# A two-layer transformer kernel: first loads regrouped and reissued, and the first units of its attention loop reordered

## The chip, the cores and the metric

The kernel runs on all 8 cores of one Trainium2 chip, each core on its own part of the batch, with no exchange between them. The metric is the device time of the slowest core, in microseconds (us). The median of three runs before the change is 124.17 us (124.1 to 125.98).

## The reference, cut to what matters

Sixteen rows (sequences) of 256 tokens with 128 features pass through four sublayers. Each is a layer norm, a modulation from a condition vector, the sublayer itself, and a gated addition to the residual:

```python
mod = (silu(c) @ wmod)                      # shift, scale, gate for each of two sublayers of a layer
h = layernorm(x) * (1 + scale) + shift
x = x + gate * sublayer(h)                  # |gate| is kept at 0.25 or more
# sublayer 0 (SCAN):   g = sigmoid(h @ Wg + bg); H_t = (1-g)*H_{t-1} + g*h_t; out = H @ Wout.T + bout
# sublayer 1 (CHOOSE): logits = (h @ m1) @ m2 + mb; argmax over 64 in each of 8 groups;
#                      out = relu(h . w1[choice]) * w2[choice], summed over the groups, + b2
# sublayer 2 (ATTEND): 16 heads of 64, rotary embedding, causal softmax, output projection
# sublayer 3 (GELU):   out = gelu((h @ U1) @ V1 + b1) @ U2 @ V2 + b2
```

## The kernel before, in words

Each core has two rows of 256 tokens, row 0 and row 1 (`ROWS` = 2, `NT` = 2 tiles of 128 tokens for each). Everything stays in SBUF, matrix products go to eight PSUM banks, and each engine has one instruction list, written out by hand in the order in which it runs; semaphores tie the lists together. The order of the work is that of the lists: there is no scheduler.

**The beginning.** SP (L268 to L292) issues the loads of x row 0, the first part of `wmod`, x row 1, `m1T`, `m2_bias`, then, as `load_modulation` says, the later parts of `wmod` between the other weights, and last the attention weights, the rotary table, the causal mask and `woT`. ACT issues at its start `cT` (the conditions), `wg` and `bg` (L708 to L710), and after its first sigmoids `bout` and `bias` (L717, L718). POOL issues `ident` and `woutT` (L621, L622). `ident` is the identity matrix by which PE transposes (`to_d_major`, L881). While nothing has arrived PE runs nine products with a constant tile (`keep_warm`, L876). Then it multiplies the modulation (L860, which waits for `silu`), waits for `ident`, and transposes the normalised row 0, whose result DVE modulates (L337) for the gate of the scan (`find_z`, L899). ACT's two sigmoids of the scan (L728, L731) use `bg` and `minus_bg`; the latter is made on POOL (L626), which waits for both `wg` and `bg` on one semaphore.

**The entry of the attention loop.** Attention works in 16 units of two heads (`u` = 0 to 15, eight to a row). Of a unit:

- `project(u)` on PE (L1063) makes queries and keys in bank 0 (bank 2 for u = 1).
- DVE turns them: `rotate_swap` (L462), `rotate_cos` (L465); POOL multiplies with the sines and adds (`times_sine` L650, `add_turned` L659). For u = 0 the addition is DVE's (L472).
- `scores(u)` on PE (L1079) writes head h to bank `SCORE_BANKS[h % 3]`, that is 2, 1, 3, 2, ...
- `row_max(h)` on DVE (L481, L483), `exps(h)` on ACT (L792, L794), `invert(u)` on DVE (L492, L494).
- `turn(u)` on PE transposes the probabilities (L1091) and the inverted sums (L1094), ACT takes them out (L785), `weigh(u)` (L1111) multiplies with the values, `scale_heads(u)` on DVE (L510) scales, `project_out(u)` (L1137) adds to the output in bank 7.

The values of heads 0 to 7 of row 0 come from `first_v(0)` and `first_v(1)` on PE (L1049, 128x512), which ACT copies out in `first_v_out` (L811). They use the banks `FIRST_V_BANKS = (6, 3)`. Bank 3 is also the bank of the scores of head 2, so PE waits before `scores(1)` until both copies are done. Further values are made in slots of the loop (L1049, 128x256, and L806).

PE's list at the entry is `find_first(1)` (L948, which ACT copies out of banks 3 and 4 in L742), `first_v(0)`, `scores(0)`, `first_v(1)`, `project(3)`, the wait, `scores(1)`, then the output product of CHOOSE for row 1, `feed_out(1)` (L957), and the loop over the units: `turn(u)`, `project(u+4)`, `scores(u+2)`, `weigh(u)`, a slot (`fill_slot`), `project_out(u-1)`. ACT's list there is copy of values 0, `exps(0)`, `exps(1)`, copy of values 1. DVE's has between `row_max(3)` and the loop the step of row 1 out of CHOOSE (L346, L304), and then the statistics of row 1 for ATTEND (`next_stats`, L311 to L322), its negated mean (L535) and the gates of ATTEND (`find_gate`, L368). POOL makes the shift of row 1 before `times_sine(4)`, and ACT normalises row 1 (L823) at `u` = 1 of its loop. The transposition of row 1 for attention is in the slot of `u` = 2 (`TURN_SLOT`), and row 1's first projection at `project(8)`.

## Time and profile before

| | us |
|---|---|
| time, median of 3 runs | 124.17 |
| time of the profiled execution | 124.14 |
| its span, slowest core (core 0), first to last instruction | 122.3 |
| spans of the eight cores | 120.8 to 122.3 |
| busy on core 0: PE / DVE / ACT / POOL | 113.3 / 88.0 / 69.9 / 64.3 |

The span is the part of the time that the profile shows, 1.84 us less than the time of the same execution. PE has most of the chain of waits that ended last, 78% of it. PE, DVE, ACT and POOL are engines with instructions of their own, SP only issues DMAs; "SPq", "ACTq" and "POOLq" are the instruction queues of these engines that issue them.

### The profile page before, as it was taken

To read this page: it belongs to the slowest core of one execution; us is meant where nothing else is said; L and a number is where in the kernel's file an instruction comes from. 1 tells how busy PE (TensorE), PEld (TensorE's weight loads), DVE (VectorE), ACT (ScalarE), POOL (GpSimd) and SP (SyncE) were. 2 spreads that over 40 slices of the span, in tenths; PEclk is the share of its full clock that TensorE was granted. 3 is DMA by queue.
4 is the path that set the end of the run, shared out by engine and by line. 5 is a ranking of instruction groups with operands and counts; after the bars stand their busy time and mean duration, and the time that the engine had idled before them with its cause. 6 is when DMAs were issued, how large, how long until landed. Compare 5 with 4: busy or idle time off the path is not lost.

```text
span 122.3 us, 2509 instructions; the slowest of 8 cores (120.8 to 122.3 us)
## 1 busy us (share of the span) xinstructions
PE 113.3 (93%) x761; PEld 84.0 (69%) x762; DVE 88.0 (72%) x350; ACT 69.9 (57%) x218; POOL 64.3 (53%) x68
## 2 busy tenths in 40 slices
PE   5989989998999699799999999999999998999892
PEld 1575668583784396586787787687687676688891
DVE  6556779666699969887779669869769697566411
ACT  3224281662236646956965875775685694994350
POOL 4227270543347975697497867397488682000400
PEclk9999999999999999999999999999999999999999
DMA  2699995000000000000000000000000000000011
GB/s 68 144 280 278 344 365 166 0 5 0 0 0 0 3 0 5 0 3 3 0 0 5 0 0 0 5 0 3 3 0 0 5 0 0 0 0 8 0 43 43
DMA packets 3885, 5.44 MB, mean 44 GB/s; under 512 B 1150, under 2 KB 2815, under 8 KB 3872
## 3 DMA queue, kind: packets, MB, share of 16 engines
q1 hardware_dynamic: 3086, 4.95, 12.7%
q0 software_dynamic: 64, 0.13, 0.7%
q10 hardware_dynamic: 722, 0.20, 0.7%
q8 instruction: 6, 0.10, 0.3%
q14 instruction: 7, 0.06, 0.2%
HBM read 5.02 MB, written 0.26 MB: 43 GB/s over the span
## 4 chain that ended last, share of the span: by engine, by line
PE 78%; DVE 8%; DMA 4%; ACT 4%; issue 3%; POOL 1%; DVEq 0%; ACTq 0%; POOLq 0%
PE bank L1063 10%; PE bank L1111 10%; PE bank L1079 9%; PE bank L1091 8%; PE bank L1049 6%; PE bank L1137 6%; DMA ident<-in_ident_dram 4%; PE bank L957 3%; PE bank L1094 3%; PE bank L933 3%; PE bank L881 3%; PE bank L1041 2%; PE bank L869 2%; PE bank L918 2%; PE bank L928 2%
## 5 line engine op out<-in xcount | busy, mean ns | idle before, releaser
L650 POOL TENSOR_TENSOR rope_b<-rope_s,rope_tab 128x512 f32<-128x512 f32 x16 | 20.3, 1271 | 16.5 <-DVE rope_s L462 14.7
L659 POOL TENSOR_TENSOR qk<-rope_a,rope_b 128x512 f32<-128x512 f32 x15 | 19.1, 1276 | 1.2
L597 POOL TENSOR_TENSOR rstd<-var_eps,minus_half 128x2 f32<-128x2 f32 x8 | 6.1, 761 | 23.7 <-DVE var_eps L322 23.6
L785 ACT ACTIVATE turned<-bank 128x512 f32<-128x512 f32 x31 | 16.8, 595 | 2.0 <-PE bank L1094 1.8
L1063 PE MATMUL bank<-hT,w_attn 128*128 128x256 f32 x64 | 16.5, 381 | 0.0
L1079 PE MATMUL bank<-qk 64*128 64x128 f32 (+1 forms) x128 | 14.8, 350 | 1.2 <-ACT val L811 1.2
L794 ACT ACTIVATE probs<-bank,nmax 128x256 f32<-128x256 f32 x32 | 15.4, 481 | 0.0
L483 DVE CUSTOM_DVE_ANT_0 bank<-bank,causal 128x256 f32<-128x256 f32 x32 | 14.9, 465 | 0.0
L1111 PE MATMUL bank<-turned,val 128*64 128x256 f32 (+1 forms) x128 | 13.7, 337 | 0.5 <-ACT turned L785 0.5
L792 ACT ACTIVATE probs<-bank,nmax 128x128 f32<-128x128 f32 x32 | 11.8, 369 | 3.1 <-DVE nmax L483 3.1
L1111 PEld LDWEIGHTS bank<-turned,val 128*64 128x64 f32 x128 | 8.0, 136 | 7.5 <-issue 5.2
L1091 PE MATMUL bank<-ident,probs 128*128 128x128 f32 x96 | 13.1, 273 | 0.0
L1079 PEld LDWEIGHTS bank<-qk 64*128 64x128 f32 x128 | 8.4, 186 | 6.7 <-issue 3.8
L806 ACT ACTIVATE val<-bank 128x256 f32<-128x256 f32 x12 | 4.6, 383 | 14.5 <-PE bank L1049 14.5
L1063 PEld LDWEIGHTS bank<-hT,w_attn 128*128 128x128 f32 x64 | 11.1, 190 | 1.5 <-issue 0.5
L462 DVE STREAM_SHUFFLE rope_s<-bank 128x512 f32<-128x512 f32 x16 | 11.7, 728 | 0.0
L1091 PEld LDWEIGHTS bank<-ident,probs 128*128 128x128 f32 x96 | 11.0, 141 | 0.1
L481 DVE CUSTOM_DVE_ANT_0 bank<-bank,causal 128x128 f32<-128x128 f32 x32 | 9.5, 296 | 2.1 <-PE bank L1079 1.9
L465 DVE TENSOR_TENSOR rope_a<-bank,rope_tab 128x512 f32<-128x512 f32 x16 | 10.8, 673 | 0.0
L1049 PE MATMUL bank<-w_attn,hT 128*128 128x256 f32 (+1 forms) x28 | 10.5, 458 | 0.0
L462 DVE LOAD_MASK_SELECT rope_s<-bank x16 | 0.2, 14 | 11.4 <-PE bank L1063 11.2
L510 DVE TENSOR_TENSOR oT<-bank,turned 128x256 f32<-128x256 f32 x16 | 6.7, 419 | 0.8 <-PE bank L1111 0.8
(121 smaller groups left out, 224.6 us busy)
## 6 DMA issues: line engine op xcount, KB each, us to landing
w_attn<-in_w_attn_dram SPq DMA_DIRECT2D x3, 512.0 KB, 5.8
wmod<-in_wmod_dram SPq DMA_DIRECT2D x4, 192.0 KB, 5.8
w<-in_w_dram SPq DMA_DIRECT2D x2, 256.0 KB, 6.0
rope_tab<-in_rope_dram SPq DMA_DIRECT2D x1, 512.0 KB, 7.2
woT<-in_woT_dram SPq DMA_DIRECT2D x1, 512.0 KB, 8.8
x<-in_x_dram SPq DMA_DIRECT2D x2, 128.0 KB, 4.1
m_bias<-in_m_bias_dram SPq DMA_DIRECT2D x1, 130.0 KB
bias<-in_bias_dram ACTq DMA_DIRECT2D x1, 128.0 KB, 6.1
```

Of the source, the lines that this page charges most:

```text
L462: dve.stream_shuffle(rope_s[:, u % 2, :], project_bank(u)[:, :], SWAP).then_inc(swapped, 1)
L483: dve.tensor_tensor_reduce(s[:, P:3 * P], s[:, P:3 * P], causal[:, :], -1.0, FAR, ALU.add, ALU.min, nmax[:, h % 4, 1:2]).then_inc(nmax_don ...
L650: pool.tensor_tensor(rope_b[:, u % 2, :], rope_s[:, u % 2, :], rope_tab[:, 2:4, :].rearrange("p a t -> p (a t)"), ALU.mult)\
L659: pool.tensor_tensor(qk[:, u % QK_DEPTH, :], rope_a[:, u % 2, :], rope_b[:, u % 2, :], ALU.add)\
L785: act.activation(turned[:, h % 4, :], turn_bank(u, side)[:, :], ACT.Copy).then_inc(turned_out, 1)
L792: act.activation(probs[:, h % 4, 0:P], s[:, 0:P], ACT.Exp, bias=nmax[:, h % 4, 0:1], scale=-1.0, accum_out=rsum[:, h % 4, 0:1])
L794: act.activation(probs[:, h % 4, P:3 * P], s[:, P:3 * P], ACT.Exp, bias=nmax[:, h % 4, 1:2], scale=-1.0, accum_out=rsum[:, h % 4, 1:2]).th ...
L1049: return pe.matmul(psum, hT[:, r, tok], w_attn[:, 2, cols], start=True, stop=True)
L1063: last = pe.matmul(project_bank(u)[:, i * T:(i + 1) * T], w_attn[:, i, cols], hT[:, r, :], start=True, stop=True)
L1079: last = pe.matmul(score_bank(h)[:, at], pair[:, queries], pair[:, keys], start=True, stop=True)
L1091: pe.transpose(turn_bank(u, side)[:, cols], probs[:, h % 4, cols], ident[:, :])
L1111: last = pe.matmul(weigh_bank(u)[side, kt * P:T], val[:, t, kt, head * DH:(head + 1) * DH], turned[:, h % 4, 2 * kt * P:(2 + kt) * P], sta ...
```

## The change

In the beginning:

- The conditions, `wg` and `bg` (the latter repeated on all partitions) come as one tensor `small` of 128x6 numbers by one DMA, the first of ACT. `cT`, `wg` and `bg` are views of it, and the waits for `s_wg` become waits for `s_c` or go.
- `ident` is issued by ACT instead of POOL, right behind `small`. `woutT` alone stays on POOL.
- `bout` follows as ACT's third DMA, behind a wait for its cleared tile; `bias` goes to SP's list, behind the fourth part of `wmod`.

In the entry of the attention loop:

- PE runs `scores(0)` ahead of `first_v(0)`, and `scores(1)` ahead of the wait for the copied values; `first_v(1)` uses bank 4 instead of 3.
- ACT's list becomes `exps(0)`, copy of values 0, `exps(1)`, copy of values 1.
- On DVE the statistics and the negated mean of row 1 move behind unit `u` = 0 of the loop, the gates of ATTEND behind `u` = 1.
- POOL makes the shift of row 1 at `u` = 5 instead of 4, ACT normalises row 1 at `u` = 2 instead of 1.

```diff
--- before.py
+++ after.py
@@ -29,7 +29,7 @@
 GATE_FLOOR = 0.25
 RANK_MASK = 64
 FAR = 3e38
-FIRST_V_BANKS = (6, 3)
+FIRST_V_BANKS = (6, 4)
 FEED_Y = (1, 7)
 HIDDEN_BANKS = ((6, 7), (5, 7))
 SWAP = [(i + 16) % 32 for i in range(32)]
@@ -77,7 +77,10 @@
         rope_tab = sb("rope_tab", [P, 4, T])
         filler = sb("filler", [P, 512], BF16)
         minus_half = sb("minus_half", [P, NT])
-        cT = sb("cT", [P, 2, ROWS])
+        small = sb("small", [P, 2 * ROWS + 2])
+        cT = small[:, 0:2 * ROWS].rearrange("p (n r) -> p n r", n=2)
+        wg = small[:, 2 * ROWS:2 * ROWS + 1]
+        bg = small[:, 2 * ROWS + 1:2 * ROWS + 2]
         silu = sb("silu", [P, 2, ROWS])
         silu_gate = sb("silu_gate", [P, 2, ROWS])
         wmod = sb("wmod", [P, 2, 6 * D])
@@ -86,8 +89,6 @@
         gate_sign = sb("gate_sign", [P, 4, ROWS, D])
         gate_size = sb("gate_size", [P, 4, ROWS, D])
         gate = sb("gate", [P, 4, ROWS, D])
-        wg = sb("wg", [P, 1])
-        bg = sb("bg", [P, 1])
         minus_bg = sb("minus_bg", [P, 1])
         woutT = sb("woutT", [P, D])
         bout = sb("bout", [P, D])
@@ -159,7 +160,6 @@
         s_x = by_row("x_loaded")
         s_mod = [sem(f"modulation_weights_loaded_{i}") for i in range(4)]
         s_ident = sem("identity_loaded")
-        s_wg = sem("scan_gate_loaded")
         s_bias = sem("output_biases_loaded")
         s_scan_w = sem("scan_output_weight_loaded")
         s_scan_b = sem("scan_output_bias_loaded")
@@ -176,6 +176,7 @@
         filler_set = sem("filler_set")
         consts_set = sem("constants_set")
         cleared = sem("unused_rows_cleared")
+        bout_cleared = sem("scan_bias_tile_cleared")
         silu_gated = sem("silu_sigmoid")
         silu_done = sem("silu")
         mod_ps = sem("modulations_in_psum")
@@ -282,6 +283,7 @@
                 sp.dma_start(full(dst), a[name]).then_inc(s_choose_w, 16)
             load_modulation(ATTEND)
             load_modulation(GELU)
+            sp.dma_start(bias[:, :, :], a["bias"].to_broadcast([P, 2, D])).then_inc(s_bias, 16)
             sp.dma_start(full(w2), a["w2"]).then_inc(s_w2, 16)
             for dst, name in ((u1T, "u1T"), (v1, "v1"), (u2T, "u2T"), (v2, "v2"), (b1, "b1")):
                 sp.dma_start(full(dst), a[name]).then_inc(s_rank_w, 16)
@@ -406,7 +408,7 @@
             dve.memset(filler[:, :], 1.0).then_inc(filler_set, 1)
             dve.memset(minus_half[:, :], -0.5)
             dve.memset(ones[:, :], 0.0)
-            dve.memset(bout[:, :], 0.0)
+            dve.memset(bout[:, :], 0.0).then_inc(bout_cleared, 1)
             dve.memset(m1T[RANK_MASK:, :], 0.0)
             dve.memset(hm[RANK_MASK:, :], 0.0)
             dve.memset(m2_bias[RANK_MASK:, :], 0.0).then_inc(cleared, 1)
@@ -531,10 +533,6 @@
             apply_gate(CHOOSE, 1, bank[FEED_Y[1]][:, 0:T])
             add_step(dve, CHOOSE, 1)
             row_max(3)
-            next_stats(CHOOSE, 1)
-            dve.tensor_scalar(minus_mean[:, :], mean_var[:, ATTEND, NT:2 * NT, 0], -1.0, None, ALU.mult)\
-               .then_inc(negated, 1)
-            find_gate(ATTEND)
             for u in range(UNITS - 1):
                 if u >= 1:
                     scale_heads(u - 1)
@@ -550,6 +548,12 @@
                 invert(u + 1)
                 if u < UNITS - 3:
                     row_max(2 * u + 5)
+                if u == 0:
+                    next_stats(CHOOSE, 1)
+                    dve.tensor_scalar(minus_mean[:, :], mean_var[:, ATTEND, NT:2 * NT, 0], -1.0, None, ALU.mult)\
+                       .then_inc(negated, 1)
+                if u == 1:
+                    find_gate(ATTEND)
                 if u == 6:
                     find_gate(GELU)
                 if u == UNITS - 5:
@@ -618,11 +622,10 @@
                                    bias_gated[:, BIASED.index(n), r, :].unsqueeze(1).to_broadcast([P, NT, D]), ALU.add)\
                     .then_inc(each["biased"][r], 1)
 
-            pool.dma_start(full(ident), a["ident"]).then_inc(s_ident, 16)
             pool.dma_start(full(woutT), a["woutT"]).then_inc(s_scan_w, 16)
             pool.wait_ge(consts_set, 1)
             find_rstd(SCAN, 0)
-            pool.wait_ge(s_wg, 32)
+            pool.wait_ge(s_c, 16)
             pool.tensor_scalar(minus_bg[:, :], bg[:, :], -1.0, 0.0, ALU.mult, ALU.add).then_inc(bg_turned, 1)
             gate_sign_of(SCAN)
             find_rstd(SCAN, 1)
@@ -667,7 +670,7 @@
 
             pool.wait_ge(s_attn_c, 32)
             for u in range(UNITS):
-                if u == 4:
+                if u == 5:
                     find_rstd(ATTEND, 1)
                     pool.wait_ge(negated, 1)
                     pool.wait_ge(each["rstd"][1], nth("rstd", ATTEND))
@@ -705,17 +708,15 @@
 
         @block.scalar
         def _(act):
-            act.dma_start(full(cT), a["cT"]).then_inc(s_c, 16)
-            act.dma_start(full(wg), a["wg"]).then_inc(s_wg, 16)
-            act.dma_start(bg[:, :], a["bg"].to_broadcast([P, 1])).then_inc(s_wg, 16)
+            act.dma_start(full(small), a["small"]).then_inc(s_c, 16)
+            act.dma_start(full(ident), a["ident"]).then_inc(s_ident, 16)
+            act.wait_ge(bout_cleared, 1)
+            act.dma_start(bout[RANK_MASK:RANK_MASK + 1, :], a["bout"]).then_inc(s_scan_b, 16)
 
             act.wait_ge(consts_set, 1)
             act.activation(unused[:, :], minus_half[:, 0:1], ACT.Sigmoid)
             act.wait_ge(s_c, 16)
             act.activation(silu_gate[:, :, :], cT[:, :, :], ACT.Sigmoid).then_inc(silu_gated, 1)
-            act.wait_ge(cleared, 1)
-            act.dma_start(bout[RANK_MASK:RANK_MASK + 1, :], a["bout"]).then_inc(s_scan_b, 16)
-            act.dma_start(bias[:, :, :], a["bias"].to_broadcast([P, 2, D])).then_inc(s_bias, 16)
 
             def copy_gates(n, b, at):
                 act.wait_ge(gate_ps, n + 1 if n <= CHOOSE else 4)
@@ -811,12 +812,11 @@
                 act.activation(val[:, 0, j, 0:2 * V_COLS], bank[FIRST_V_BANKS[j]][:, :], ACT.Copy)\
                    .then_inc(L[ATTEND]["v"][0], 1)
 
-            first_v_out(0)
             for h in range(2):
                 exps(h)
-            first_v_out(1)
+                first_v_out(h)
             for u in range(UNITS):
-                if u == 1:
+                if u == 2:
                     act.wait_ge(each["rstd"][1], nth("rstd", ATTEND))
                     act.wait_ge(shifted, 1)
                     for j in range(NT):
@@ -968,7 +968,6 @@
                                          start=True, stop=True)
                 last.then_inc(uv_ps, 1)
 
-            pe.wait_ge(s_wg, 32)
             find_z(0)
             pe.wait_ge(consts_set, 1)
             pe.wait_ge(s_scan_b, 16)
@@ -1155,13 +1154,13 @@
 
             find_first(1, (3, 4))
             pe.wait_ge(s_attn_w[2], 16)
+            scores(0)
             first_v(0)
-            scores(0)
             pe.wait_ge(L[CHOOSE]["picked"][1], 2)
             first_v(1)
             project(3)
+            scores(1)
             pe.wait_ge(L[ATTEND]["v"][0], 2)
-            scores(1)
             pe.wait_ge(L[CHOOSE]["hid"][1], 2)
             for half in range(2):
                 feed_out(1, half)
@@ -1222,8 +1221,6 @@
     wq, wk, wv = i["L1_attn_wq"], i["L1_attn_wk"], i["L1_attn_wv"]
     shared = {
         "wmod": np.stack([i["L0_wmod"], i["L1_wmod"]], axis=1),
-        "wg": i["L0_attn_Wg"].reshape(D, 1),
-        "bg": i["L0_attn_bg"].reshape(1, 1),
         "woutT": i["L0_attn_Wout"].T,
         "bias": np.stack([i["L0_ffn_b2"], i["L1_ffn_b2"]]).reshape(1, 2, D),
         "bout": i["L0_attn_bout"].reshape(1, D),
@@ -1247,7 +1244,8 @@
         rows = slice(c * ROWS, (c + 1) * ROWS)
         own = {
             "x": i["L0_attn_x"][rows].reshape(TILES, P, D).transpose(1, 0, 2),
-            "cT": np.stack([i["L0_c"][rows].T, i["L1_c"][rows].T], axis=1),
+            "small": np.concatenate([i["L0_c"][rows].T, i["L1_c"][rows].T, i["L0_attn_Wg"].reshape(D, 1),
+                                     np.broadcast_to(i["L0_attn_bg"].reshape(1, 1), (D, 1))], axis=1),
         }
         per_core.append({**shared, **{f"in_{k}_dram": np.ascontiguousarray(v) for k, v in own.items()}})
     nc = bacc.Bacc("TRN2", target_bir_lowering=False)
```

ACT's list at its start, before. In these rows "DMA" is a load that the engine issues and `unused` a tile that only serves to load the function table early:

```order
L708 DMA cT<-in_cT_dram 128x4
L709 DMA wg<-in_wg_dram 128x1
L710 DMA bg<-in_bg_dram 128x1
L713 ACT_TABLE_LOAD
L713 ACTIVATE unused<-minus_half 128x1
L715 ACTIVATE silu_gate<-cT 128x4
```

The same place now:

```order
L711 DMA small<-in_small_dram 128x6
L712 DMA ident<-in_ident_dram 128x128
L714 DMA bout<-in_bout_dram 1x128
L717 ACT_TABLE_LOAD
L717 ACTIVATE unused<-minus_half 128x1
L719 ACTIVATE silu_gate<-small 128x4
```

There are still three issues ahead of the table load; the second is now the identity, and the load of `bout`, which had followed the sigmoids, is the third.

PE's list at the entry of the attention loop, before; L1049 is a `first_v`, L1079 the four products of a `scores`, L1063 a `project`:

```order
L948 MATMUL bank4<-hitsT,first_bf 128x256 x2
L1049 MATMUL bank6<-w_attn,hT 128x512
L1079 MATMUL bank2<-qk 128x128
L1079 MATMUL bank1<-qk 128x128
L1079 MATMUL bank2<-qk 128x256
L1079 MATMUL bank1<-qk 128x256
L1049 MATMUL bank3<-w_attn,hT 128x512
L1063 MATMUL bank0<-hT,w_attn 128x256 x2
L1079 MATMUL bank3<-qk 128x128
```

The same place now:

```order
L948 MATMUL bank4<-hitsT,first_bf 128x256 x2
L1078 MATMUL bank2<-qk 128x128
L1078 MATMUL bank1<-qk 128x128
L1078 MATMUL bank2<-qk 128x256
L1078 MATMUL bank1<-qk 128x256
L1048 MATMUL bank6<-w_attn,hT 128x512
L1048 MATMUL bank4<-w_attn,hT 128x512
L1062 MATMUL bank0<-hT,w_attn 128x256 x2
L1078 MATMUL bank3<-qk 128x128
```

The scores of unit 0 have passed the first values, and the second values no longer write the bank that the last row's scores need.

DVE's list from the end of `row_max(3)` on, before:

```order
L311 BN_STATS stats<-x 128x6 x2
L318 BN_AGGR mean_var<-stats 128x2 x2
L322 TENSOR_SCALAR var_eps<-mean_var 128x2
L535 TENSOR_SCALAR minus_mean<-mean_var 128x2
L368 SCALAR_TENSOR_TENSOR gate<-gate_size,gate_sign 128x256
L462 STREAM_SHUFFLE rope_s<-bank 128x512
L465 TENSOR_TENSOR rope_a<-bank,rope_tab 128x512
L481 ISA bank,nmax<-bank,causal 128x128
L481 ISA nmax 128x1
L483 ISA bank,nmax<-bank,causal 128x256
L483 ISA nmax 128x1
L492 RECIPROCAL inv<-rsum 128x4
```

The list now, from the inversion of unit 1 on; the turning of unit 4 and `row_max(4)` stand right ahead of these rows, directly behind `row_max(3)`:

```order
L494 RECIPROCAL inv<-rsum 128x4
L496 STREAM_SHUFFLE inv_wide<-inv 128x256
L483 ISA bank,nmax<-bank,causal 128x128
L483 ISA nmax 128x1
L485 ISA bank,nmax<-bank,causal 128x256
L485 ISA nmax 128x1
L313 BN_STATS stats<-x 128x6 x2
L320 BN_AGGR mean_var<-stats 128x2 x2
L324 TENSOR_SCALAR var_eps<-mean_var 128x2
L553 TENSOR_SCALAR minus_mean<-mean_var 128x2
L512 TENSOR_TENSOR oT<-bank,turned 128x256
L464 STREAM_SHUFFLE rope_s<-bank 128x512
```

The statistics have moved from ahead of the turning of unit 4 to behind `row_max(5)`, ahead of the scaling of unit 0's heads; the gates have moved one unit further.

## Rows read from the trace of the kernel before

**Rows 1.** Spans of the cores: the slowest and the fastest.
```profile
core 0: 122.3 us, clock 1.000
...
core 4: 120.8 us, clock 1.000
```

**Rows 2.** Chain that ended last, core 0, the beginning: start us, us, what.
```profile
1.24 5.36 DMA ident<-in_ident_dram
...
8.19 0.43 PE bank L876
...
11.17 0.22 PE bank L876
...
16.89 1.98 PE bank L918 x4
```

**Rows 3.** Timeline, core 0, the beginning: start us, us, engine, line, operation.
```profile
5.26 0.85 PE L860 MATMUL bank<-silu,wmod 128*128 128x2 f32 x4
5.47 0.60 DVE L329 TENSOR_SCALAR xn<-x,mean_var,rstd 128x128 f32<-128x128 f32 x2 [0.84 <-POOL rstd L597]
```

**Rows 4.** DMA issues, core 0: size, and us from issue to landing.
```profile
ident<-in_ident_dram POOLq DMA_DIRECT2D x1, 64.0 KB, 5.4
...
wg<-in_wg_dram ACTq DMA_DIRECT2D x1, 0.5 KB, 3.4
bg<-in_bg_dram ACTq DMA_DIRECT2D x1, 0.5 KB, 5.5
```

**Rows 5.** Chain that ended last, core 2, the beginning.
```profile
1.24 4.95 DMA ident<-in_ident_dram
...
16.48 1.98 PE bank L918 x4
```

**Rows 6.** Chain that ended last, core 1: a late part of wmod.
```profile
5.17 9.28 DMA wmod<-in_wmod_dram
```

**Rows 7.** Timeline, core 0, POOL: first use of `bias`.
```profile
23.46 0.72 POOL L610 TENSOR_TENSOR bias_gated<-gate,bias 128x256 f32<-128x256 f32 x1
```

**Rows 8.** Chain that ended last, core 0, entry of the attention loop.
```profile
36.97 0.86 PE bank L1049 x2
37.83 0.88 PE bank L1079 x8
...
39.50 0.46 ACT probs L792 x2
...
41.22 0.49 ACT val L811
...
42.69 2.00 PE bank L957 x16
...
46.31 0.35 DVE stats L311 x2
...
47.11 0.16 DVE gate L368
...
47.45 0.72 DVE rope_s L462 x2
...
49.96 0.44 PE bank L1094 x2
50.40 0.87 PE bank L1063 x4
...
53.55 0.44 PE bank L1137 x4
...
54.87 0.86 PE bank L1063 x4
```

**Rows 9.** Timeline, core 0, DVE ahead of the first scores.
```profile
36.50 0.68 DVE L472 TENSOR_TENSOR qk<-rope_a,rope_b 128x512 f32<-128x512 f32 x1
...
37.96 0.67 DVE L465 TENSOR_TENSOR rope_a<-bank,rope_tab 128x512 f32<-128x512 f32 x1
```

**Rows 10.** Waits, core 0, 36 to 54 us: us in total, times, longest.
```profile
PE bank L1079 <- ACT val L811: 1.2, 1, 1.2
```

## The prediction, as put on record before the run

> **What bounds the kernel now.** I read the spans of all cores first. The time is that of the slowest core, core 0, and the fastest is 1.5 us shorter [rows 1], although all run the same program; so the cores differ in something that is settled early. Then I read the chain of waits that ended last, in order of time. From about 50 us to the tail it is PE without a gap, in units of 4.47 us (54.87 less 50.40, one `project` to the next [rows 8]), and neither part of the change touches that stretch. What can change is how early PE reaches it. Two stretches ahead of it hold something other than PE.
>
> The first is the beginning. The chain starts with the load of `ident`, issued at 1.24 and landed at 6.60 [rows 2]. The timeline shows that PE could have gone on earlier: the modulation products end at 6.11 and the normalised tile at 6.07 [rows 3].
>
> The second is the entry of the attention loop. PE's `scores(1)` waits 1.2 us for ACT's second copy of values [rows 10]; before it lie in the chain the first maximum, two heads of exponentials and that copy, 39.50 to 41.71 [rows 8]. And PE waits for unit 1's inverted sums, which follow on DVE behind the statistics, the gates and the turning of unit 4, until 49.96 [rows 8].
>
> **The beginning, part by part.** ACT still issues three DMAs before its table load. `ident` takes the place of `wg`, issued at about 1.2 us. The row of `wg` says 3.4 us to landing, that of `bg`, the next on the same queue, 5.5 us [rows 4]. So `ident` lands between 1.2 + 3.4 = 4.6 and 1.2 + 5.5 = 6.7 us. It is larger than both, 64 KB instead of 0.5, and must be there by 6.11. I take the side of `wg`, whose place it has, and allow 5 to 6 us. The transposes then start at 6.15 instead of 6.65: 0.5 us on core 0. With the other end nothing is gained; a load of x that is held up by `ident` beside it could cost as much as 0.3, since DVE's statistics wait for it.
>
> The Trainium skill speaks against a large gain here: "DMA: Bandwidth & Descriptors", section on issuing engines not being separate DMA queues, says that loads started by different engines run on the same 16 DMA engines and that another issuer saves only time on its sequencer. By that rule `ident` would come hardly earlier, and the sum would be about 122.7 us. The trace shows the two 64 KB and 0.5 KB loads 2 us apart, but no large one in ACT's second place, so it doesn't decide.
>
> That half us counts only as far as core 0 stays the slowest. Core 2 reached the first logits (L918) at 16.48, core 0 at 16.89; core 2 got `ident` at 6.19 and gains 0.1 at most [rows 2, 5]. After the change they stand at 16.39 and 16.4. So the slowest core gains 0.5.
>
> The rest of this part I cost at nothing. `minus_bg` gets its input 2 us earlier, but the gate's product on PE comes later than it. `bias` moves behind the fourth part of `wmod`; POOL first uses it at 23.46 [rows 7], over 10 us after the issue, so POOL is hidden, and its 128 KB no longer run beside the weights of the beginning. That can help core 1, whose chain holds a part of `wmod` that took 9.28 us [rows 6]; it isn't the slowest. SP's later issues each start one issue (some 0.45 us) later; the weights of attention are all there well before use. `woutT` on POOL moves up. `bout` is issued earlier; its wait is for a memset that is done by the time ACT comes to it, and if it weren't, the table load behind it would be late, and `silu` with it.
>
> **The entry, step by step, at the old times.** DVE has the turned queries of unit 0 at 36.50 + 0.68 = 37.18 [rows 9]. `scores(0)` now starts at 37.23 and with 0.88 ends at 38.11; the two products of values at 0.86 each end at 39.83 [rows 8], `project(3)` (0.87) at 40.70 and `scores(1)` at 41.6. Its bank 3 is free and its wait for values is gone; PE saves the 1.2 us there. But the wait for both copies now stands directly behind, ahead of `feed_out(1)`. When are the copies done? DVE turns until 38.63 [rows 9], so the first maximum comes 0.15 earlier at best and the exponentials start at 39.35 instead of 39.50. Two heads take 41.22 - 39.50 = 1.72 us, a copy 0.49 [rows 8], and both copies are now inside or behind: 39.35 + 1.72 + 2 x 0.49 = 42.05. So `feed_out(1)` starts at 42.10 instead of 42.69. Of 1.2 us saved 0.6 stays; PE idles again for 0.5 us.
>
> `feed_out` takes 2.00 and ends at 44.10. From there to the end of `project_out(0)` is two units of work less one `project_out`: 2 x 4.47 - 0.44 = 8.50 us [rows 8]. Before it took from 44.69 to 53.99, 9.30 us; the difference is the wait for the inverted sums. Is it gone? DVE's new order turns unit 4 as soon as PE has projected it. PE does `turn(0)` (0.88) and `project(4)` (0.87), so at 45.85; DVE starts at 45.92. From that start to the use of the inverted sums lay 49.96 - 47.45 = 2.51 us [rows 8], so they are usable at 48.43. PE wants them when it has done all of unit 0 without `project_out` (4.03) and six transposes (0.66): 44.10 + 4.69 = 48.79. There are 0.36 us in hand. Next on DVE are a maximum (some 0.6, about half of the 1.1 us that the 2.51 leave beside the two turning instructions), statistics and mean (47.11 - 46.31 = 0.80) and the scaling of unit 0 (about 0.4): 50.25, where `weigh(1)` wants it at about 50.75. That is hidden too, with 0.5 in hand. The gates, a unit later, delay nothing that PE wants; POOL gates `woT` with them only after unit 5. Row 1's normalisation has from 49.9 to the slot of unit 2, past 55 us.
>
> So `project_out(0)` ends at 44.10 + 8.50 = 52.60 instead of 53.99: 1.39 us. Bounds: at least the 0.6 of `feed_out`, at most both waits entirely, 1.2 + 0.8 = 2.0, less the new one of `scores(0)` for the queries (0.26), some 1.7.
>
> **Sum.** 0.5 + 1.39 = 1.89 us off the profiled execution's 124.14, which is within 0.03 of the median of the runs: 122.25, and I say 122.3. From unit 2 on every list has its old order and PE has no wait, so what is gained stays. A measurement of this kernel tells about 2% from no change, that is 2.5 us; the forecast is 1.5%.
>
> **Rivals.**
> 1. *The identity comes no earlier* (the third place's 5.5 us). For it: `bg`, far smaller, needed that. Against: it is second. Only the entry counts: 124.14 - 1.39 = 122.75.
> 2. *The wait on DVE moves instead of going.* There are 0.36 us in hand at the inverted sums. If DVE's list is later than that by 0.8, PE gains only at `feed_out`: 124.14 - 0.5 - 0.6 = 123.0. Against it: DVE is free when `project(4)` ends.
> 3. *PE's clock rises earlier on the late cores.* The same 128x512 product takes 0.43 us at 8.19 and 0.22 at 11.17 on core 0 [rows 2], its two levels of 1.2 and 2.4 GHz, though the granted clock reads 1.00 throughout. Ahead of the rise PE had nine warming products, the gap for `ident`, and dense work after it. That gap goes. The fastest core is 1.5 us shorter, 0.5 of it `ident`'s; if the rise came early on every core, 1.0 more: 121.25. Against: core 2, with hardly a gap, was late too. The Trainium skill, "TensorE: Matmul & The Clock Gate", part 1, says that the monitor behind the clock runs freely, so that the point of the rise differs from run to run whatever the kernel; that would leave some core late each time and no gain here.
> 4. *Slower: the clock rises later.* With PE's early work placed otherwise, the lower level could last past 11.2. Each us of it doubles PE's work and costs up to half a us, so from 3.8 us on (a rise at 15) the whole gain is eaten. If it lasted to the first logits at 16.89: 5.7/2 = 2.85 lost, 124.14 - 1.89 + 2.85 = 125.1. Nothing in the eight cores shows a rise so late.
>
> **How the numbers follow.** Forecast 0.60, rival 1 0.15, rival 2 0.10, rival 3 0.12, rival 4 0.03. The range goes from rival 3 (121.3, a little above its full price) to both of rivals 1 and 2 in part (123.2). Faster by over 2% is under 121.7: rival 3 and a little of the forecast, 0.13. Slower by over 2% needs 126.6: 0.01. The rest, 0.86, is within.
>
> **What would show it.** Right: no wait for `ident` in any core, transposes at 6.1 to 6.2; PE's wait for ACT's copy directly ahead of L957 at some 0.5 us, not ahead of `scores(1)`; no wait at L1093 for the inverted sums; `project_out(0)` ending 1.4 us earlier against the first logits. Wrong: L1093 or `weigh(1)` waits for DVE, a core waits for x longer than before, or the spacing of units is not 4.47 us.

## The result, and the profile after

The changed kernel takes 122.57 us (median of 5 runs, 121.94 to 123.23). The kernel before takes 124.17 us (median of 5, 123.93 to 126.16). The ratio of the two is 0.986 with a 95% interval of 0.9829 to 0.9892: faster by 1.4%, some 1.7 us. The forecast was 122.3. The profiled execution took 122.11 us, 2.03 less than the profiled one of before. Executions over 1.5% longer than the fastest of their kernel, most of them with a core at a lower granted clock (0.97 or 0.99 instead of 1.00), are left out of the ratios, and of the medians and counts given below for the experiments.

The spans of the cores, after; 0.6 us lie between the fastest and the slowest, where there had been 1.5 [rows 1]:

```profile
core 2: 120.2 us, clock 0.998
core 3: 120.3 us, clock 1.000
...
core 5: 119.7 us, clock 1.000
```

The chain that ended last, after, core 3 (start us, us, what), at the beginning and at the entry of the attention loop:

```profile
5.47 0.64 PE bank L860 x4
6.11 0.53 PE bank L881 x2
...
15.64 1.98 PE bank L918 x4
...
40.26 0.49 ACT val L812
...
40.80 2.06 PE bank L957 x16
...
42.96 0.43 DVE step L348
...
43.42 0.04 DVE x L306
43.46 1.03 issue
...
47.16 0.45 DVE inv_wide L496 x2
...
47.65 0.44 PE bank L1093 x2
...
51.24 0.44 PE bank L1136 x4
```

Read it against [rows 2, 3, 8]. No load stands in the chain any more: the transposes follow the modulation products at 6.11 (by the timeline they start at 5.92 to 6.26 over the cores). The first logits start at 15.64; over the eight cores that is 15.33 to 15.74, where the latest had been 16.89. That is 1.15 us off the latest core. From the first logits to `project_out(0)` (L1136) it is 51.24 - 15.64 = 35.60 us. Before it was 53.55 - 16.89 = 36.66 [rows 2, 8]; so 1.06 are gained. The part up to L957 gave 0.64 of it: 42.69 - 16.89 = 25.80 before, 40.80 - 15.64 = 25.16 after.

Two things in the chain are not as forecast. Ahead of L957 stands the copy of values, but PE idled little for it. And ahead of L1093 the chain still runs through DVE: the wait for the inverted sums has shrunk, not gone. PE's waits of this stretch, after, core 3 (us in total, times, longest):

```profile
PEld bank L957 <- ACT val L812: 0.6, 1, 0.6
...
PEld bank L1093 <- DVE inv_wide L496: 0.4, 1, 0.4
...
PE bank L957 <- ACT val L812: 0.2, 1, 0.2
```

Where DVE is late is the piece "issue" of 1.03 us behind the addition to row 1 of x, in which DVE waits for nothing that the chain can name. The timeline of the same core shows the two engines that work there (start us, us, engine, line, operation):

```profile
42.96 0.42 DVE L348 TENSOR_TENSOR step<-bank,gate 128x256 f32<-128x256 f32 x1 [0.16 <-PE bank L957]
43.02 1.27 POOL L662 TENSOR_TENSOR qk<-rope_a,rope_b 128x512 f32<-128x512 f32 x1
43.42 1.15 DVE L306 TENSOR_TENSOR x<-x,step 128x256 f32<-128x256 f32 x1
...
47.29 1.27 POOL L662 TENSOR_TENSOR qk<-rope_a,rope_b 128x512 f32<-128x512 f32 x1
...
48.09 0.48 DVE L313 BATCH_NORM_STATS2 stats<-x 128x6 f32<-128x128 f32 x2
```

The same two instructions in the kernel before, core 0:

```profile
43.98 1.27 POOL L659 TENSOR_TENSOR qk<-rope_a,rope_b 128x512 f32<-128x512 f32 x1
...
45.23 0.42 DVE L304 TENSOR_TENSOR x<-x,step 128x256 f32<-128x256 f32 x1
```

The addition took 0.42 us when POOL's ended at 45.25, as it began. Now it starts 0.40 into POOL's and takes 1.15; it ends 0.28 after POOL's end at 44.29. It is 1.15 or 1.16 on all eight cores. Not every DVE instruction beside POOL's addition is slow: the one that makes the step (L348) reads PSUM and `gate` in SBUF and takes 0.42, and the statistics (L313), with one operand in SBUF, take 0.48 as before. What is held up is an instruction with both operands in SBUF. The Trainium skill, "SBUF — State Buffer", section "Who interferes with whom", says that a DVE instruction with two SBUF inputs contends with a GpSimd (POOL) instruction that reads SBUF, and that with at most one, outside DVE's two-port modes, it doesn't. The trace agrees on both counts: 1.15 us with two, 0.42 and 0.48 with one.

The loads of the beginning, after, core 0 (size, us from issue to landing):

```profile
bias<-in_bias_dram SPq DMA_DIRECT2D x1, 128.0 KB, 7.9
...
ident<-in_ident_dram ACTq DMA_DIRECT2D x1, 64.0 KB, 3.7
...
small<-in_small_dram ACTq DMA_DIRECT2D x1, 3.0 KB, 3.0
```

Over the cores `ident` lands 2.9 to 4.3 us after its issue; on core 0 it had been 5.4 [rows 4]. No core waits for `ident`, `small` or a part of `wmod`. Two wait 0.3 and 0.4 us for x.

### The profile page after: what moved, and what is told of

Same layout as the page of the kernel before. It is cut to its first block, busy times and chain, and to the rows that moved or that the text cites. A ratio compares the mean times of both kernels' runs of the same rounds, so it can differ in the third digit from the quotient of the medians.

```text
span 120.3 us, 2508 instructions; the slowest of 8 cores (119.7 to 120.3 us)
## 1 busy us (share of the span) xinstructions
PE 112.3 (93%) x762; PEld 83.0 (69%) x762; DVE 88.6 (74%) x350; ACT 69.9 (58%) x218; POOL 63.8 (53%) x67
## 4 chain that ended last, share of the span: by engine, by line
PE 76%; DVE 12%; ACT 4%; issue 4%; POOL 1%; DVEq 0%; ACTq 0%
PE bank L1110 10%; PE bank L1062 9%; PE bank L1078 8%; PE bank L1090 8%; PE bank L1136 6%; PE bank L1048 6%; PE bank L876 4%; PE bank L957 3%; PE bank L1093 3%; PE bank L881 3%; PE bank L933 2%; PE bank L1040 2%; DVE rope_s L464 2%; DVE rope_a L467 2%; PE bank L918 2%
## 5 line engine op out<-in xcount | busy, mean ns | idle before, releaser
L1062 PE MATMUL bank<-hT,w_attn 128*128 128x256 f32 x64 | 16.5, 381 | 0.0
```

The costliest lines, as they stand in the source:

```text
L1062: last = pe.matmul(project_bank(u)[:, i * T:(i + 1) * T], w_attn[:, i, cols], hT[:, r, :], start=True, stop=True)
```

## The experiments

Ten kernels ran, in three sets (`e1` to `e4`, `e6` to `e9`, `e10` and `e11`). Each set has its own runs of the kernel before, and ratios are to those. "Late core" is used below for one whose first logits start at 16.5 us or later in a profile. For runs without a trace it is one whose span is at least 0.9 us over the second-shortest of its execution, and the second-shortest itself is called the undisturbed core.

### The halves apart

`e1_start_only` is the changed kernel with the entry of before; `e2_entry_only` is the kernel before with the entry of after. The diff of the first:

```diff
-FIRST_V_BANKS = (6, 4)
+FIRST_V_BANKS = (6, 3)
...
+            next_stats(CHOOSE, 1)
+            dve.tensor_scalar(minus_mean[:, :], mean_var[:, ATTEND, NT:2 * NT, 0], -1.0, None, ALU.mult)\
+               .then_inc(negated, 1)
+            find_gate(ATTEND)
...
-            scores(0)
             first_v(0)
+            scores(0)
...
-            scores(1)
             pe.wait_ge(L[ATTEND]["v"][0], 2)
+            scores(1)
```

> Only the loads of the beginning are changed, the entry is that of before. If the two parts simply add, as the forecast has it, this gains what the first logits come earlier: the first logits on PE (L918) start at 15.3 to 15.8 us on every core instead of 15.4 to 16.9, and the time is 0.5 to 1.1 us under before (ratio 0.991 to 0.996). The entry keeps its 36.66 us from the first logits to project_out(0). Rival: the beginning is hidden by the entry's waits; then the ratio is 1.000.

> Only the entry is changed, the loads are those of before. From the first logits to project_out(0) it takes 35.6 us as in the changed kernel instead of 36.66, so 1.06 us less on every core, ratio 0.991 to 0.992. DVE's addition of row 1's step (L304) takes 1.15 us instead of 0.42, since the place in the entry decides that and not the loads. First logits spread over the cores by a us or more, as before. Rival: the entry gains its forecast 1.39 where the loads are the old ones, and L304 takes 0.42.

Measured: the beginning alone 123.67 us, ratio 0.9944 (0.9908 to 0.9979), some 0.7 us. The entry alone 123.21 us (three runs), ratio 0.9879 (0.981 to 0.9949). On the undisturbed core (median over the runs) the spans are 121.1 before, 120.85 with the beginning, 119.9 with the entry, 119.7 to 119.8 with both. So the entry gives 1.1 to 1.2 us to every core, and the beginning some 0.2; what more the slowest core gains comes from cores that are less often late.

In `e1_start_only` the addition to x takes 0.42 us, in `e2_entry_only` 1.14 to 1.16: the held-up addition belongs to the entry. And in the profile of `e1_start_only` three cores (0, 2, 6) were late, first logits at 16.63 to 16.74, although PE waited for no load on them; the expectation of 15.3 to 15.8 on every core missed. So the clean beginning of the changed kernel's own profile was in part luck. Of `e2_entry_only`, waits of core 3:

```profile
POOL minus_bg L628 <- DMA bg<-in_bg_dram: 2.2, 1, 2.2
...
PE bank L882 <- DMA ident<-in_ident_dram: 0.5, 1, 0.5
```

### The held-up addition

`e3_max_first` lets row 1's maximum pass the addition on DVE, so that less of it lies beside POOL's:

```diff
-            add_step(dve, CHOOSE, 1)
             row_max(3)
+            add_step(dve, CHOOSE, 1)
```

> The changed kernel with row_max(3) ahead of DVE's addition of row 1's step (L306). Theory: an addition of two SBUF tiles on DVE cannot run while POOL's addition of queries runs (43.02 to 44.29 us in the changed kernel), and ends 0.28 after it. Then row_max(3), which reads PSUM, runs beside POOL and takes its usual 0.6, the addition behind it starts at about 44.0 and takes 0.6 to 0.7 instead of 1.15, and the inverted sums of unit 1 come 0.3 to 0.4 earlier: PE waits at most 0.1 at L1093, the stretch from first logits to project_out(0) is 35.2 to 35.35 instead of 35.6, ratio to before 0.983 to 0.984. Rival: the 1.15 us come from a late operand (the gated bias or the step); then it still ends late wherever it stands, and PE's wait stays or the stretch stays 35.6.

Measured: 122.69 us, ratio 0.9848 (0.9812 to 0.9885). The addition, core 5:

```profile
43.13 1.27 POOL L662 TENSOR_TENSOR qk<-rope_a,rope_b 128x512 f32<-128x512 f32 x1
...
44.01 0.68 DVE L306 TENSOR_TENSOR x<-x,step 128x256 f32<-128x256 f32 x1
```

It ends 0.28 to 0.29 us after POOL's end here too, though it starts later: 0.68 to 0.70 us now. PE's wait at L1093 is gone, and by the first product in the timeline the stretch from the first logits to `project_out(0)` is 35.10 us, against 35.44 after and 36.50 before. The median doesn't show it: three cores of its profile reached the first logits only at 16.55 to 17.07.

Order and contention are both changed there. `e9_step_psum` keeps the order of the changed kernel and only writes the step to the free half of its PSUM bank instead of SBUF, so that the addition reads one operand there:

```diff
-            apply_gate(CHOOSE, 1, bank[FEED_Y[1]][:, 0:T])
-            add_step(dve, CHOOSE, 1)
+            step_ps = bank[FEED_Y[1]][:, T:2 * T].rearrange("p (j d) -> p j d", j=NT)
...
+            dve.tensor_tensor(step_ps, bank[FEED_Y[1]][:, 0:T].rearrange("p (j d) -> p j d", j=NT),
+                              gate[:, CHOOSE, 1, :].unsqueeze(1).to_broadcast([P, NT, D]), ALU.mult)\
...
+            dve.tensor_tensor(row_tiles(1), row_tiles(1), step_ps, ALU.add).then_inc(each["x"][1], 1)
```

> The changed kernel in its own order; only the step of row 1 out of CHOOSE is written to the free half of PSUM bank 7 instead of SBUF, so that DVE's addition x + step reads one operand from SBUF and one from PSUM. If the 1.15 us come from two SBUF operands beside POOL's addition, it now takes 0.4 to 0.6 although it stands at the same place and POOL's addition runs beside it, and PE's wait for the inverted sums goes: 31.7 us from the first logits to L1093 as in the run with row_max(3) first, instead of 32.0. If the place or an operand that comes late made it, it takes 1.15 again.

Measured: 122.39 us, ratio 0.9868 (0.984 to 0.9895). The addition, core 3:

```profile
43.26 1.28 POOL L669 TENSOR_TENSOR qk<-rope_a,rope_b 128x512 f32<-128x512 f32 x1
43.67 0.42 DVE L541 TENSOR_TENSOR x<-x,bank 128x256 f32<-128x256 f32 x1
```

It starts 0.41 into POOL's, as in the changed kernel, and takes 0.42 us on all eight cores. The stretch is 35.10 to 35.12, and no wait is left at the inverted sums. This settles the cause: only where an operand lay was changed, and it took away 0.73 of the 1.15 us.

### The wait ahead of feed_out(1)

`e6_feed_first` is `e3_max_first` with PE's wait for the copied values, which `feed_out(1)` doesn't need, behind it:

```diff
             scores(1)
-            pe.wait_ge(L[ATTEND]["v"][0], 2)
             pe.wait_ge(L[CHOOSE]["hid"][1], 2)
             for half in range(2):
                 feed_out(1, half)
+            pe.wait_ge(L[ATTEND]["v"][0], 2)
```

> The changed kernel with row_max(3) ahead of DVE's addition, and PE's wait for the two copied values behind feed_out(1) instead of ahead of it. PE's last idle time there, 0.2 us ahead of L957, goes; the product needs only what DVE picked, ready 0.8 us earlier. First logits to the start of L957 25.0 us instead of 25.16, to project_out(0) about 34.9 by the timeline instead of 35.09, ratio 0.983. Rival: DVE's exponent-side work (inverted sums of unit 0, turning of unit 3) holds PE instead at L1093, then nothing is gained on the run with row_max(3) first (35.09).

Measured: 122.16 us, ratio 0.9847 (0.9822 to 0.9873). The stretch is 34.82, 0.27 under `e3_max_first`. The chain of core 3 shows PE going from `scores(1)` to L957 without a gap:

```profile
39.54 0.86 PE bank L1078 x8
40.40 1.98 PE bank L957 x16
42.38 0.66 PE bank L1090 x6
```

So 0.2 to 0.3 us was all that this wait cost. The addition starts earlier again and took 0.96 to 0.98, which nothing waits for here.

### The identity's queue

`e4_ident_pool` is the changed kernel with `ident` issued by POOL again:

```diff
-            act.dma_start(full(ident), a["ident"]).then_inc(s_ident, 16)
...
+            pool.dma_start(full(ident), a["ident"]).then_inc(s_ident, 16)
```

> The changed kernel with the identity issued by POOL again, ahead of woutT; all else stays (small, bout, bias where the change has them). If the identity's place made the gain of the beginning, it lands at 5.2 to 6.6 us again, PE waits for it on some cores by 0.1 to 0.8 us, first logits of the slowest core come 0.3 to 1.0 us later than in the changed kernel, ratio to before 0.988 to 0.993. If the merged small load and the moved bias did it, the identity lands early enough here as well and the ratio is 0.984 to 0.988, as in the changed kernel.

Measured: 123.09 us, ratio 0.9883 (0.9847 to 0.9918). `ident` lands 3.6 to 5.3 us after its issue, in the middle of the cores 4.4, and PE waits for it again on four of the eight, here core 1, which was late:

```profile
PEld bank L881 <- DMA ident<-in_ident_dram: 0.6, 1, 0.6
...
PE bank L881 <- DMA ident<-in_ident_dram: 0.5, 1, 0.5
```

Over all profiles the median landing is 4.6 us with POOL as the issuer (24 cores, 3.6 to 5.4) and 3.7 with ACT (72 cores, 2.9 to 5.5). The ranges overlap, and two of the three kernels with POOL as the issuer have the other loads of before as well. With the issuer alone changed it is 4.4 against 3.7 in the changed kernel and 3.8 in `e3_max_first` of the same set, so some 0.6 us in the middle, with eight cores each. What is plain is PE's wait: four of eight cores here, none of the 72 with ACT. A gain in the time isn't shown: 0.9883 is also the ratio of the changed kernel in the last set (`e11_changed_again`).

### What makes a core late

All late cores of these profiles but two show the same: the nine warming products took 4.0 us, the first transposes started at 6.14 or later, and PE's products stay at the lower level until 9.4 to 11 us. Here is one, PE's timeline of `e11_changed_again` (the changed kernel once more, below), core 0, first logits at 16.54:

```profile
5.26 0.85 PE L860 MATMUL bank<-silu,wmod 128*128 128x2 f32 x4
6.33 0.66 PE L881 MATMUL bank<-ident,xn 128*128 128x128 f32 x2 [0.22 <-DVE xn L331]
6.79 1.06 PE L869 MATMUL bank<-wmod,silu 128*128 128x128 f32 x4
```

And the changed kernel, core 5, not late (15.33):

```profile
5.26 0.65 PE L860 MATMUL bank<-silu,wmod 128*128 128x2 f32 x4
5.92 0.41 PE L881 MATMUL bank<-ident,xn 128*128 128x128 f32 x2
6.17 0.61 PE L869 MATMUL bank<-wmod,silu 128*128 128x128 f32 x4
```

The four products of L869 take 1.06 at 1.2 GHz and 0.61 at 2.4, with the same granted clock of 1.00 in the rows.

The two others are cores 4 and 6 of `e3_max_first`. Their warming products took 3.6 us, so the clock had risen early. Then PE stood idle for 1.2 and 1.5 us, waiting for a part of `wmod`, and some 1.6 us after that wait they fell back to the lower level. Core 4:

```profile
6.30 0.58 PE L860 MATMUL bank<-silu,wmod 128*128 128x2 f32 x4 [1.22 <-DMA wmod<-in_wmod_dram]
...
6.99 0.61 PE L869 MATMUL bank<-wmod,silu 128*128 128x128 f32 x4
...
7.87 1.17 PE L899 MATMUL bank<-hT,small 128*128 128x256 f32 x2
```

For the first kind, the suspicion was that the short idle ahead of the transposes sets whether the clock rises there. Two kernels fill that gap, both from `e3_max_first`: `e7_fill_gap` by one filler product, `e8_gates_first` by gate products that are needed anyway.

```diff
+            pe.matmul(bank[5][:, 0:256], filler[:, 0:P], filler[:, 0:256], start=True, stop=True)
```

> The changed kernel with row_max(3) ahead of DVE's addition, and one more product of the constant tile (128x256) between PE's modulation products and the first transposes. So far, in six profiles, every core whose nine warming products ran at the low level throughout and whose PE then stood idle ahead of the first transposes (they started at 6.24 or later) got the high level only at about 11 us, nearly all cores without that idle time by 7.3, and the late ones are the slowest of the chip. If the idle time makes the late rise, fewer or no cores are late here (first logits of the slowest core 15.9 at most instead of 16.6 to 17.1) and the median falls to 0.979 to 0.983. If the late rise is chance, one to three cores are late as often as before and the ratio stays at 0.985.

```diff
+            gate_products(SCAN, 7, 0)
...
-            gate_products(SCAN, 7, 0)
```

> The changed kernel with row_max(3) ahead of DVE's addition, and PE's gate products of SCAN (L869, 0.85 us at the low level) ahead of the first transposes instead of behind them. It fills the same idle time with work that is needed. By the idle-time theory no core rises late; but the transposes come 0.2 to 0.9 us later on the cores that were early, whose first logits move from 15.4 to 15.8 or 16.0; the slowest core's are at 16.0, ratio 0.981 to 0.985. By chance: late cores as before and all cores later by up to 0.4, ratio 0.986 to 0.989.

Measured: 122.14 us, ratio 0.9852 (0.9821 to 0.9882), and 122.15 us, ratio 0.9866 (0.9829 to 0.9903). Neither profile has a late core; the latest first logits are at 15.97 and 16.30. But neither ratio is better than the 0.9848 of `e3_max_first`, as both were expected to be, and in all their runs together 10 of 96 cores were late. The filler was tried once more, in the next kernel.

### All of it together, beside the changed kernel once more

`e10_all_mended` joins the edits of `e3_max_first`, `e9_step_psum`, `e6_feed_first` and `e7_fill_gap`. `e11_changed_again` is the changed kernel without an edit.

> The changed kernel with four small edits together: the step of row 1 written to the free half of its PSUM bank, that row's maximum ahead of the addition, PE's wait for the copied values behind feed_out(1), and one filler product in the gap ahead of the first transposes. My theory (the chain at the entry was held by one DVE addition beside POOL's and by the wait for the copies, and the late rise of the clock by PE's gap): the addition takes 0.42 us, first logits to project_out(0) about 34.8 us as with the wait moved alone (35.44 in the changed kernel), no late core, first logits at 15.3 to 16.3 on every core; some 0.6 us under the changed kernel's time in the same call, ratio to before about 0.98. Rival (the entry's gain is taken back by noise between cores and by the tail): the stretch is shorter but the median is within 0.3 us of the changed kernel's.

> The changed kernel as it is, once more, to have its median and its late cores beside the mended one's on the same chip. Theory that its clean profile was part luck: at least one core in this profile rises late (first logits at 16.5 or later) and the median is 122.6 to 123.0. Rival (the change itself ends the late rises): no late core again, first logits under 15.8 on all eight, and a median of 122.1 to 122.5. The stretch from the first logits to project_out(0) stays 35.4 to 35.6 us and the addition to row 1 takes 1.15 us either way.

Measured: `e10_all_mended` 122.21 us, ratio 0.9812 (0.9778 to 0.9846); `e11_changed_again` 122.99 us, ratio 0.9883 (0.986 to 0.9905). The mended kernel is 0.8 us faster on the same chip, the intervals don't overlap, and its undisturbed core is at 119.2 against 119.7. The stretch is 34.82 to 34.83 on the cores, against 35.44 to 35.48. The chain of `e10_all_mended`, core 3, is PE alone:

```profile
39.95 0.86 PE bank L1086 x8
40.80 1.98 PE bank L965 x16
...
50.83 0.45 PE bank L1144 x4
```

But two of its cores were late in spite of the filler. Core 5, first logits at 16.64:

```profile
5.26 0.85 PE L867 MATMUL bank<-silu,wmod 128*128 128x2 f32 x4
5.97 0.37 PE L899 MATMUL bank<-filler 128*128 128x256 bf16 x1
6.43 0.66 PE L888 MATMUL bank<-ident,xn 128*128 128x128 f32 x2
6.88 1.06 PE L876 MATMUL bank<-wmod,silu 128*128 128x128 f32 x4
```

Core 3 of the same profile, not late (15.85):

```profile
5.97 0.37 PE L899 MATMUL bank<-filler 128*128 128x256 bf16 x1
6.14 0.64 PE L888 MATMUL bank<-ident,xn 128*128 128x128 f32 x2
```

So the theory that this filler ends the late rise falls. That idle time makes it is not refuted by these two: the filler was too short for them. It ends at 6.34 and the transposes start at 6.43 (6.49 on core 7), while on core 3 they follow without a gap. But idle time alone doesn't make a core late either: on core 6 the transposes came still later (6.68), after 0.29 us of idle time, and it wasn't late (16.09). What PE mostly waits for there is the normalised row ("<-DVE xn" in the rows of `e11_changed_again`), which comes late behind the load of x: on both late cores DVE had waited for x, 0.5 and 0.6 us. So it had on 7 of the 11 late cores where ACT issues `ident` and nothing fills the gap, though also on 12 cores there that weren't late.

`e11_changed_again` had two late cores as well (0 and 2), which bears out that the first profile's clean beginning was luck. Counted over all runs that the comparisons use, late cores are 85 of 280 (30%) where POOL issues `ident`, 56 of 296 (19%) where ACT does and nothing fills the gap, and 16 of 136 (12%) where something does. The three kernels with POOL agree (63 of 208, 7 of 24, 15 of 48). If cores are taken as independent, chance alone gives the first step in 0.2% of cases and the second in 7%. So late cores are rarer with the identity early, perhaps rarer still with a filler; what decides for one core in one execution stays open.

## Why the prediction was right where it was, and where not

**The time** was right within 0.3 us in the runs of the result, and within 0.7 in `e11_changed_again` (122.57 and 122.99, against 122.3), inside the range both times. The forecast gain of 1.89 us was a little too large: the two ratios make it 1.7 and 1.5. That the sum came so near is in part luck, since its two terms missed in opposite directions: in the two profiles the beginning gave 0.65 us more than forecast and the entry 0.33 less.

**The load of `ident`.** I allowed 5 to 6 us for its landing; it landed at 1.2 + (2.9 to 4.3), earlier than even the lower end for most cores. What the step needed, no wait for it and transposes at 6.1 to 6.2, came: 6.11 on core 3. Rival 1 said that it would come no earlier; against it speaks `e4_ident_pool`, where only the issuer differs and PE waits for the load again. The Trainium skill, "DMA: Bandwidth & Descriptors", section "Issuing engines are not separate DMA queues", is the rule that the forecast held against this gain. By it the issuer should matter little. The measurement decides: the load came some 0.6 us earlier in the middle, and the waits for it went.

**The term of the beginning, 0.5 us,** missed in its working. In the two profiles the latest first logits came 1.15 earlier, and over the runs of `e1_start_only` the time was 0.7 (0.3 to 1.1) shorter, so that the number lies inside what was measured. But the argument went by the two slowest cores of one profile as if their lateness belonged to them. It belongs to the execution: the late cores are others each time (0 before, 0, 2, 6 and then 3, 4 in the halves apart). The undisturbed core gains only 0.2. Rival 3 (the clock rises earlier on the late cores, 121.25) is right as a tendency and wrong as an end of it: late cores fell from 30% to 19% of cores, not to none, and with eight cores one is late in most executions all the same (29 of the 37 with `ident` on ACT and nothing in the gap). By "TensorE: Matmul & The Clock Gate", part 1, of the Trainium skill the point of the rise would differ from run to run whatever the kernel. The runs agree that it differs within one kernel; but how often it is late moved with the kernel (30% and 19%).

**The other edits of the beginning at nothing** held for the forecast's core. On others PE waited for `bg` and for a later part of `wmod` (in `before` 0.5 to 1.0 us for the one on four cores, 0.2 and 0.6 for the other on two), and these waits went. A wait for the first part of `wmod` comes and goes with either order of loads: it is 0.5 and 0.7 us on two cores of `e2_entry_only`, none in the changed kernel's profiles, 0.3 to 1.5 on three cores of `e3_max_first` and 0.4 to 0.7 on three of `e8_gates_first`.

**`feed_out(1)` 0.6 us earlier** was right: 0.64. But I expected PE to idle 0.5 us there, and it idled 0.2; `e6_feed_first` got back 0.27 by moving the wait. The copies were rightly placed, and the end of `scores(1)` 0.2 to 0.3 too early.

**The wait for the inverted sums gone, with 0.36 us in hand,** is the step that failed, by the prediction's own sign (L1093 waits for DVE), and with it the entry's term: 1.39 forecast, 1.06 measured. The working priced DVE's list in front of the turning of unit 4 at its old durations, and took DVE as free when `project(4)` ends. The addition to x had been 0.42 because it began as POOL's ended. Against the first logits it now starts 0.56 us earlier (27.78 instead of 28.34) and POOL's addition 0.29 later (27.38 instead of 27.09), so they overlap. Of the 0.73 us that it takes longer DVE had some 0.25 to spare until `project(4)` ends. The inverted sums were used 32.01 us after the first logits, where the working has 31.54 for when they are usable: 0.47 late. And PE wanted them at 31.73 (`e3_max_first`, which doesn't wait), 0.17 before the working's 31.90, so that there were only 0.19 in hand. 0.47 - 0.19 = 0.28 us is the wait. That is rival 2's mechanism, at less than half of its price: it said that the 0.8 us would all go, and 0.33 did. `e9_step_psum` shows the cause, `e3_max_first` that the missing 0.33 us come back (35.44 to 35.10).

**From unit 2 on** nothing changed, as forecast: the spacing of units is 4.47 us before and after.

## What to carry to other kernels

When an instruction is moved, its old duration holds only with its old neighbours: look up what the other engine on the same memory does at the new time, above all for a DVE instruction with both operands in SBUF beside POOL. A wait with a small margin (0.36 us here) can't be called hidden before that is looked up. And when all cores run the same program, compare the undisturbed core for what the code gives, and count over many executions how often a core is late; the slowest core of one profile can't tell one from the other.

## What the runs showed of the hardware that was not expected

- A DVE addition of 128x256 with both operands in SBUF ends 0.28 to 0.29 us after POOL's addition, from three different starts inside it: 1.15, 0.97 and 0.68 us instead of 0.42. With one operand in PSUM it stays at 0.42 us (`e9_step_psum`).
- PE's products run at the lower of the two levels (four 128x128 products of L869 in 1.06 us instead of 0.61) while the granted clock in the rows reads 1.00; in `e3_max_first`, where cores 4 and 6 waited for a part of `wmod` and then fell back, their mean clock was 0.985 and 0.986.
- A load of 64 KB issued by ACT in second place landed 3.7 us after its issue, the same load from POOL after 4.4 (medians of eight cores, only the issuer changed), and PE waited for it with POOL alone. The ranges overlap (2.9 to 4.3 and 3.6 to 5.3).
